# Cross attention and layer opening: softmax steps in halves, top-2 by minima, cross values of both batches in one matmul, another order of the tile

**Profile.** One profiled execution on the slowest core, in us unless ns is written; L12 is line 12 of the kernel. 1 busy time (PEld: TensorE's weight loads), 2 busy tenths in 40 slices (PEclk: granted clock), 3 DMA queues, 4 the chain that ended last, 5 costly groups with the idle time before them and its releaser, 6 DMA issues.

```text
span 434.8 us, 9413 instructions
## 1 busy us (share of the span) xinstructions
PE 394.0 (91%) x3624; PEld 273.7 (63%) x3624; DVE 347.0 (80%) x663; ACT 216.3 (50%) x550; POOL 319.9 (74%) x377
## 2 busy tenths in 40 slices
PE   0766799999999999999999898899999999999964
PEld 0563568688687787887886667565565554554543
DVE  2357698988898898889988989999999873873734
ACT  1657437457556476484574443645534444344230
POOL 4570378788788788787888987679899985784711
PEclk9956699999999999999999999999999999999969
DMA  8900000000000000000020025400000000000000
GB/s 288 408 3 2 2 1 3 0 2 2 2 2 2 2 2 2 3 2 2 2 93 8 2 58 187 145 2 3 0 2 0 2 3 0 6 7 2 13 0 24
DMA packets 5308, 13.94 MB, mean 32 GB/s; under 512 B 784, under 2 KB 1936, under 8 KB 5264
## 3 DMA queue, kind: packets, MB, share of 16 engines
q1 hardware_dynamic: 5264, 13.35, 8.9%
HBM read 12.83 MB, written 0.52 MB: 31 GB/s over the span
## 4 chain that ended last, share of the span: by engine, by line
PE 81%; DVE 7%; ACT 4%; POOL 3%; issue 2%; DMA 1%; POOLq 0%; DVEq 0%; SPq 0%; ACTq 0%
PE ps L798 23%; PE ps L564 7%; PE ps L592 6%; PE ps L594 5%; PE ps L593 5%; PE ps L533 4%; PE ps L499 4%; PE ps L790 4%; PE ps L667 3%; PE ps L624 3%; PE ps L600 3%; PE ps L871 2%; DVE gy L1310 2%; PE ps L521 2%; PE ps L876 2%
## 5 line engine op out<-in xcount | busy, mean ns | idle before, releaser
L1310 DVE TENSOR_TENSOR gy<-ps,gate 128x512 f32<-128x512 f32 x128 | 84.8, 683 | 10.0 <-PE ps L594 7.2
L1649 POOL TENSOR_TENSOR gy<-gy 128x512 f32<-128x512 f32 x62 | 81.7, 1317 | 12.4 <-DVE gy L1310 12.2
L1714 POOL TENSOR_TENSOR g_lo<-gy,g_hi 128x512 fp32r<-128x512 f32 x54 | 71.3, 1339 | 13.2 <-ACT g_hi L1141 12.7
L1583 DVE TENSOR_TENSOR gy<-ps,oT_all 128x512 f32<-128x512 f32 x84 | 54.4, 679 | 14.2 <-PE ps L790 14.0
L592 PE MATMUL ps<-wv_hi,srcT_hi 128*128 128x512 f32 x128 | 59.2, 463 | 4.3 <-DVE gy L1310 3.3
L1141 ACT ACTIVATE g_hi<-gy 128x512 fp32r<-128x512 f32 x54 | 33.8, 630 | 38.3 <-DVE gy L1583 27.7
L593 PE MATMUL ps<-wv_lo,srcT_hi 128*128 128x512 f32 x128 | 51.2, 400 | 0.0
L594 PE MATMUL ps<-wv_hi,srcT_lo 128*128 128x512 f32 x128 | 51.0, 398 | 0.0
L1651 POOL TENSOR_TENSOR gy<-gy 128x256 f32<-128x256 f32 x62 | 47.1, 760 | 4.9
L798 PE MATMUL ps<-g_lo,wo_hi 64*128 64x512 f32 x160 | 50.3, 626 | 0.0
L1714 POOL TENSOR_TENSOR g_lo<-x_att,g_hi 128x512 fp32r<-128x512 f32 x26 | 34.5, 1331 | 9.8 <-ACT g_hi L1141 9.8
(11 more groups left out here) (204 smaller groups left out, 851.9 us busy)
## 6 DMA issues: line engine op xcount, KB each, us to landing
oT_all<-in_Wv SPq DMA_DIRECT2D x8, 512.0 KB, 11.0
big_w<-in_Wo SPq DMA_DIRECT2D x8, 512.0 KB, 3.4
x_all<-in_x SPq DMA_DIRECT2D x1, 512.0 KB, 3.6
c_all<-in_ctx SPq DMA_DIRECT2D x1, 512.0 KB, 4.5
gy<-in_mask SPq DMA_DIRECT2D x1, 512.0 KB, 6.0
Wq_sb<-in_Wq SPq DMA_DIRECT2D x1, 512.0 KB, 6.7
Wk_sb<-in_Wk SPq DMA_DIRECT2D x1, 512.0 KB, 7.4
late_w<-in_const_sel SPq DMA_DIRECT2D x1, 512.0 KB, 3.6
```

What stands on the lines that cost most here:

```text
L1310: dve.tensor_tensor(gy[:, h % 4], Y[h % 2].rearrange("p (e n) -> p e n", e=E), gate[:, i % 2, 0, h, :].unsqueeze(2).broadcast_to([P, E, HD ...
L1583: dve.tensor_tensor(g_ring[(STEPS * hf + s) % RING], BC[s % 4], oT_all[:, 2 * quad + pair, hf * HTOK:(hf + 1) * HTOK], ALU.mult).then_inc( ...
L1649: pool.tensor_tensor(g[:, :, 0:4, :], g[:, :, 0:4, :], g[:, :, 4:8, :], ALU.add).then_inc(f_es.sem, 1)
L1714: pool.tensor_tensor(g_lo[:, q % 4, :], g_ring[(STEPS * hf + s) % RING], g_hi[:, q % 4, :].bitcast(F32), ALU.subtract).then_inc(p_lo.sem, 1)
```

**Old kernel.**

| quantity | value |
|---|---|
| time, median of 3 runs | 437.28 us (437.03 to 438.03) |
| profiled execution, time | 436.59 us |
| profiled execution, span | 434.8 us |
| PE busy | 394.0 us (91%) |
| DVE busy | 347.0 us (80%) |
| POOL busy | 319.9 us (74%) |
| ACT busy | 216.3 us (50%) |
| first gated value (`f_gate_value` of tile 0, head 0) starts | 53.49 us after the span's start |
| granted TensorE clock, mean of the span | 0.963 |

**Task.**

```python
x = x + xattn(layernorm(x), ctx, mask)     # 16 heads of 8, own layernorms of x and ctx inside
x = x + ffn(layernorm(x))

def xattn(x, kv, mask):
    q, (k, v) = ln(x) @ w_q, split(ln(kv) @ w_kv)
    attn = softmax(where(mask == 0, -1e9, q @ k.T * 8 ** -0.5))
    return (attn @ v) @ w_proj + b_proj

def gate(x, Wsel):                         # 16 heads, 8 experts, the best 2
    s = sigmoid(einsum('bsd,hed->bhse', x, Wsel))
    return s * one_hot(top_k(s, 2)).sum(-2)

def moe_attn(x):                           # 16 heads of 64, rotary q and k
    v = einsum('bsd,bhse,hedp->bhsp', x, gate(x, Wsel_v), Wv)
    o = softmax(q @ k.T / 8) @ v
    return einsum('bhsp,bhse,hepd->bsd', o, gate(x, Wsel_o), Wo)
```

**Change tried.**

- The opening's cross softmax works in halves of 8 heads: maximum, exponentials, transposes and copies each come in two steps. Tile 0 is a group by itself: its statistics, its reciprocal deviations (`x_rstd_one`), its projections and its scores come ahead of tile 1's. Centering in the opening moves from ScalarE to VectorE. The statistics of tiles 2 to 7 stand before the first maximum. Tile 0's gates are finished on VectorE (`g_gates_first`), not on GpSimd and ScalarE.
- The top-2 search runs on 1 + exp(-logit), smallest first, not on its reciprocal, the sigmoid; the reciprocal is then taken of the two found values alone (128x32 in place of 128x256).
- The cross values of a head are one matmul for both batches: the value tile has two column groups, each zero in the rows of the other batch, so one matmul with all 128 rows gives both. The result lies in one bank, heads split over the partition halves, and is transposed by four 64x64 matmuls. The rows of `w_proj` are permuted on the host to match.
- In the tiles, the copies of query blocks and values move from VectorE to ScalarE (`x_cut`), and every engine's calls stand in another order.
- The low parts of weight pieces are shared out otherwise: six on GpSimd, two on VectorE in tile 0; ScalarE rounds six and VectorE two.

```diff
...
-        x_v = sb("x_v", [P, XH, XD + 1])
+        x_v = sb("x_v", [P, XH, 2, XD + 1])
...
+        WV_DVE, WV_POOL = (6, 7), (0, 1, 2, 3, 4, 5)
+        ROUND_ACT, ROUND_DVE = (0, 1, 2, 3, 6, 7), (4, 5)
...
+            def x_ptrans(j, half=None):
+                r = at_room(j)
+                if half == 0:
+                    pe.wait_ge(xs_eh.sem, xs_eh.at(j))
+                else:
+                    pe.wait_ge(xs_e.sem, xs_e.at(j))
+                for k in range(8) if half is None else range(4 * half, 4 * half + 4):
                     mm = pe.transpose(r.X[:, P * k:P * k + P], r.p[:, 2 * k:2 * k + 2, :].rearrange(
                         "p h s -> p (h s)"), ident)
-                mm.then_inc(xs_pt.sem, 1)
+                mm.then_inc(xs_pth.sem if half == 0 else xs_pt.sem, 1)
...
             def x_values(j, half):
                 r = at_room(j)
-                if half == 0:
+                if opening(j) and half == 0:
+                    pe.wait_ge(xs_atth.sem, xs_atth.at(j))
+                elif opening(j) or half == 0:
                     pe.wait_ge(xs_att.sem, xs_att.at(j))
-                for k in range(XH // 2 * half, XH // 2 * (half + 1)):
-                    for b in range(2):
-                        h = (k + XH // 2 * b) % XH
-                        rows = slice(SEQ * b, SEQ * b + SEQ)
-                        mm = pe.matmul(x_o_bank(r, h)[rows, (XD + 1) * (h % 8):(XD + 1) * (h % 8 + 1)],
-                                       r.att[rows, h, :], r.v[rows, h, :], start=True, stop=True)
+                for h in range(XH // 2 * half, XH // 2 * (half + 1)):
+                    own, at = slice(SEQ * (h % 2), SEQ * (h % 2) + SEQ), 2 * (XD + 1) * (h // 2)
+                    mm = pe.matmul(r.X0[own, at:at + 2 * (XD + 1)], r.att[:, h, :],
+                                   r.vs[:, h, :], start=True, stop=True)
                 if half == 1:
                     mm.then_inc(xs_pv.sem, 1)
...
                 pe.wait_ge(xs_o.sem, xs_o.at(j))
-                pe.transpose(r.X1[:, 0:P], r.o[:, :, :].rearrange("p h d -> p (h d)"), ident).then_inc(xs_ot.sem, 1)
+                for a in range(2):
+                    own = slice(SEQ * a, SEQ * a + SEQ)
+                    for b in range(2):
+                        to = slice(SEQ * b, SEQ * b + SEQ)
+                        mm = pe.matmul(r.X1[own, to], r.o[own, to], ident[own, own], start=True, stop=True)
...
             def tile(i, d, g, x):
+                if x is not None:
+                    x_transpose(x)
                 f_value(i, 0)
+                if i > 0:
+                    f_project(i, 0)
                 f_value(i, 1)
                 if i > 0:
-                    f_project(i, 0)
                     f_project(i, 1)
-                if x is not None:
-                    x_transpose(x)
                 f_value(i, 2)
-                f_value(i, 3)
                 if x is not None:
                     x_project(x)
-                if g is not None:
-                    g_transpose(g)
+                f_value(i, 3)
                 if d is not None:
                     d_values(d, 0)
                     d_values(d, 1)
                     d_sums(d)
                 if g is not None:
-                    g_logits(g)
+                    g_transpose(g)
                 f_value(i, 4)
                 f_value(i, 5)
+                if g is not None:
+                    g_logits(g)
+                f_value(i, 6)
+                f_value(i, 7)
                 if x is not None:
                     x_scores(x, 0)
+                f_qtrans(i)
+                f_ktrans(i)
+                if x is not None:
                     x_scores(x, 1)
-                f_qtrans(i)
-                f_value(i, 6)
-                f_value(i, 7)
-                f_ktrans(i)
                 f_value(i, 8)
                 f_value(i, 9)
                 f_scores(i, 0)
...
             x_transpose(0)
+            x_project(0)
             x_transpose(1)
-            x_project(0)
-            x_project(1)
             x_scores(0, 0)
             x_scores(0, 1)
+            x_project(1)
             x_scores(1, 0)
-            x_ptrans(0)
+            x_ptrans(0, 0)
+            x_ptrans(0, 1)
             x_scores(1, 1)
             x_values(0, 0)
             x_values(0, 1)
             x_otrans(0)
             x_out(0)
+            x_ptrans(1, 0)
+            x_ptrans(1, 1)
             g_transpose(0)
             pe.wait_ge(loads["wsel"].sem, 16)
             g_logits(0)
+            x_values(1, 0)
+            x_values(1, 1)
             pe.wait_ge(loads["qk"].sem, 32)
             f_project(0, 0)
-            f_project(0, 1)
-            x_ptrans(1)
-            x_values(1, 0)
-            x_values(1, 1)
             x_otrans(1)
             x_out(1)
+            f_project(0, 1)
             pe.wait_ge(loads["idb"].sem, 16)
             tile(0, None, 1, 2)
...
+            def x_cut(j):
+                r = at_room(j)
+                act.wait_ge(xs_proj.sem, xs_proj.at(j))
+                q = r.X0[:, 2 * P:3 * P].rearrange("p (b s) -> p b s", b=2)
+                for k in range(4):
+                    act.activation(r.qd[:, :, k // 2, k % 2, :], q, ACT.Copy,
+                                   scale=head_block[:, k:k + 1]).then_inc(xs_cut.sem, 1)
+                for b in range(2):
+                    own = slice(SEQ * b, SEQ * b + SEQ)
+                    act.activation(r.v[own, :, b, 0:XD], r.X0[own, 0:P].rearrange("p (h d) -> p h d", d=XD),
+                                   ACT.Copy).then_inc(xs_cut.sem, 1)
...
             x_norm(0)
+            x_value_copy(0)
             x_norm(1)
-            round_wv(0, 4)
-            x_exp(0)
-            x_att_copy(0)
-            round_wv(4, 6)
+            round_wv(0)
+            round_wv(1)
+            round_wv(2)
+            round_wv(3)
+            x_exp(0, 0)
+            x_exp(0, 1)
+            x_att_copy(0, 0)
+            x_att_copy(0, 1)
+            x_exp(1, 0)
             x_ot_copy(0)
-            round_wv(6, 7)
+            x_exp(1, 1)
             x_keep(0)
-            round_wv(7, 8)
-            x_src(0)
+            x_att_copy(1, 0)
+            x_att_copy(1, 1)
             g_src(0)
             g_src_hi(0)
             g_logit(0)
             g_plus_one(0)
-            x_exp(1)
-            x_att_copy(1)
+            round_wv(6)
+            x_ot_copy(1)
+            round_wv(7)
+            x_keep(1)
             f_q_out(0)
             f_k_out(0)
-            x_ot_copy(1)
-            f_take_gates(0)
-            x_keep(1)
             x_center(2)
-            x_src(1)
             tile(0, None, 1, 2)
...
+                dve.wait_ge(xs_cut.sem, xs_cut.at(j))
+                dve.tensor_tensor(r.kT[:], r.X0[:, 3 * P:4 * P], keep_k[:, j, :], ALU.mult).then_inc(xs_qk.sem, 1)
+
+            def x_cut(j):
+
+                r = at_room(j)
+                dve.wait_ge(xs_proj.sem, xs_proj.at(j))
+                dve.tensor_tensor(r.kT[:], r.X0[:, 3 * P:4 * P], keep_k[:, j, :], ALU.mult).then_inc(xs_qk.sem, 1)
                 q = r.X0[:, 2 * P:3 * P].rearrange("p (b o s) -> p b o s", b=2, o=1)
                 dve.tensor_tensor(r.qd[:].rearrange("p b a h s -> p b (a h) s"), q.broadcast_to([P, 2, 4, SEQ]),
                                   head_block.rearrange("p (o h q) -> p o h q", o=1, q=1).broadcast_to([P, 2, 4, SEQ]),
-                                  ALU.mult).then_inc(xs_qk.sem, 1)
-                dve.tensor_tensor(r.kT[:], r.X0[:, 3 * P:4 * P], keep_k[:, j, :], ALU.mult).then_inc(xs_qk.sem, 1)
-                dve.tensor_scalar(r.v[:, :, 0:XD], r.X0[:, 0:P].rearrange("p (h d) -> p h d", d=XD), 1.0, None,
-                                  ALU.mult).then_inc(xs_qk.sem, 1)
-
...
-                if at(1):
+                if at(2):
                     dve.wait_ge(g_one.sem, g_one.at(g))
-                    dve.reciprocal(sg[:], lg_e[:]).then_inc(g_sig.sem, 1)
-                if at(2):
-                    dve.wait_ge(g_sig.sem, g_sig.at(g))
-                    dve.tensor_reduce(top[:, 0, :], sg[:], AX_X, ALU.max).then_inc(g_top.sem, 1)
...
+                    if k > 0 and at(k + 4):
+                        dve.reciprocal(top[:], top[:]).then_inc(g_sig.sem, 1)
...
+            def g_gates_first():
+
+                dve.wait_ge(g_top.sem, g_top.at(0))
+                dve.wait_ge(g_sig.sem, g_sig.at(0))
+                dve.tensor_tensor(oh1[:], oh1[:], wide(top[:, 0, :]), ALU.mult).then_inc(g_gate.sem, 1)
+                dve.tensor_tensor(oh2[:], oh2[:], wide(top[:, 1, :]), ALU.mult).then_inc(g_gate.sem, 2)
+                dve.wait_ge(g_gate.sem, g_gate.at(0))
+                dve.tensor_tensor(gate[:, 0].rearrange("p a h e -> p (a h) e"), oh1[:], oh2[:],
+                                  ALU.add).then_inc(f_gate.sem, 1)
...
             dve.wait_ge(loads["x"].sem, 16)
             dve.wait_ge(loads["ctx"].sem, 16)
-            x_stats(0, HEAD_TILES)
```

(129 more changed lines are left out.)

207 lines of the change are left out of this document (126 added, 81 removed).

**Outcome.** The kernel now needs 0.95% less time.

The changed kernel takes 433.46 us (median of 4 runs, 432.69 to 433.62), the kernel before 437.4 us beside it: the ratio is 0.9905, with a 95% interval of 0.9888 to 0.9922. That is 3.9 us faster, where 14.3 us were forecast (437.3 to 423); 433.46 lies outside the range of 417 to 430.

A forecast was written before the change was run, and what follows sets the result against it. The prediction took TensorE to bound the steady part and one dependent chain, much of it at half clock, the opening. Its sum was 437.3 - 5.5 (steady) - 9.5 (opening) + 1 (low parts) = 423.3 us; predicted 423, range 417 to 430.

The forecast's parts named there:

- The opening: Up to the first gated value: expected near 44 us, 9.5 us less than the 53.49 us read from the profile.
- 4 us up to the first logits: Opening: half the 1.97 us transpose hidden, 3.54 us values halved, start about 2 gained, statistics giving back about 1.5.
- 5 to 6 us behind them: Opening after the first logits: second tile's attention runs beside, only top-2 and three gate products remain; 5 to 6 us saved.
- The 4.33 us of both projections: Opening: old duration of both projections, taken as the level of a stretch at 1.2 GHz.
- the forecast 44: End of the opening: the first gated value was expected near 44 us.
- half of the transposes under the exponentials: Opening, cross softmax: half of the 1.97 us transpose was to hide under the exponentials.
- The steady tiles: Six tiles with cross attention: 1.0 us less TensorE time each, 6 us in all, of which 5.5 us was credited.
- The size of the values: Steady tiles: half as many cross value instructions should take about half of 2.04 us, 1.0 us less per tile.
- the transpose in four pieces costs about what one did: Steady tiles, cross output: splitting its transpose into four pieces was taken to add about no cost.
- TensorE bounds the steady part: Steady part: TensorE busy 29.7 of 30 us, VectorE 27.2, GpSimd 24.3, ScalarE 18.0; the new order should keep TensorE full.
- the low parts: Tile 0: low parts of three weight pieces run inside it and cost about 1 us.
- The way to slower, the clock,: Tile 0 wholly at 1.2 GHz: its 25 us of TensorE work costs about 16 more, near 439 us; slower had 0.04.

**Why the prediction was wrong.**

The kernel became 3.9 us faster (ratio 0.9905, 0.9888 to 0.9922), where 14.3 were forecast. The direction was right. By the sum of its terms the forecast was 14.0 us, and the profiled executions differ by 3.2: of the 10.8 us between, 7.1 are in the opening and the rest in the tiles and behind them. A tile is counted from its own first gated value to that of the next.

**The opening, forecast 9.5 us, measured 2.43 us (first gated value from 52.28 to 49.85 us).** This is the main cause of the small gain: TensorE did the changed opening at 1.2 GHz. The forecast took 4 us up to the first logits and 5 to 6 us behind them; the traces give 0.8 us (the product for the logits starts at 37.16 us, not 37.94) and 1.65 us. The step that failed was to price the steps of the opening by their old durations and to take the clock only as a risk of tile 0. The 4.33 us of both projections were read as their price at 1.2 GHz. They are not: the clock of the kernel before rose at 40.8 us, in the midst of them. The timeline of its TensorE shows both rates:

```profile
38.93 2.82 PE L564 MATMUL ps<-Wq_sb,srcT 128*128 128x512 f32 x4
41.58 1.88 PE L564 MATMUL ps<-Wk_sb,srcT 128*128 128x512 f32 x4
```

The changed opening ran on TensorE at 1.2 GHz from its first matmul to 44.3 us, while the old one had 2.4 GHz in 16.9 to 23.7 and 40.8 to 47.6 us. The first scores, which had to start early, did (14.65 us, not 17.02), and then took 4.96 us where they had 2.81; a projection took 3.71 us where full rate gives 1.88. What shows the cause is the run with matmuls that nobody reads ahead of the opening and in TensorE's waits. The clock was up in 6.6 to 16.8 us and from 33.9 us on, the first gated value came at 44.74 us, 5.1 us earlier, and the kernel took 428.4 us, in one run 424.1. Against the kernel before, 2.6 us of its gain lie ahead of the first logits and 5.0 behind them, where the clock was up. That it ends near the forecast 44 is in part luck: the forecast set out from 53.49 us, and 9.5 us less than the true 52.28 is 42.8.

The forecast also had the path behind the first logits wrong: only the top-2 and three gate products were to remain. In the changed kernel VectorE adds tile 1's residual in the middle of the top-2, and waits there for TensorE, which has tile 1's values, a projection and the output products to do first. VectorE's timeline:

```profile
45.48 0.29 DVE L1334 TENSOR_TENSOR x_s<-ps,x_s 128x128 f32<-128x128 f32 x1 [2.96 <-PE ps L577]
```

With that addition moved behind the gates, and a centering on ScalarE moved forward, the gates were ready 3.2 us earlier and the first gated value did not move (49.88 us): TensorE, at half rate up to 48.5 us in that run, ended last. The change to the first calls was itself good: with TensorE's old order of transposes, projections and scores the kernel took 436.8 us, and the first gated value came 3.0 us later.

Smaller errors sit in the same term. The old start was read as 53.49 us, which is head 1; head 0 was at 52.28, so 1.2 us of the forecast gain never existed. The halves of the softmax were to hide half of the transposes under the exponentials, about 1 us. The exponentials did end earlier (23.76 us, not 24.54), but TensorE's list has the scores of tile 1 ahead of the transposes; these waited for VectorE's copies and started the transposes at 25.61 us, later than the old 24.58.

Why the old opening was granted the full clock twice and the new one not is only partly settled. The old one got it at 16.9 us during unbroken work from 14.09 to 21.4 us. It was not the order of the first calls alone: with the old order put back into the changed kernel, 6.4 us of unbroken TensorE work from 17.2 to 23.7 us stayed at half rate. 16 matmuls ahead of the opening brought the clock up at 6.9 us, and it fell at 13.7 us, after a stretch in which TensorE had 3 us of work in 6.5; the kernel then took 433.47 us, the same as without them. The page "TensorE: Matmul & The Clock Gate" of the Trainium skill, section "What's actually happening", says that the throttled clock is the default state and that activity releases it. The runs here agree in part: the clock rose only behind work of TensorE, but work did not always raise it, as the 6.4 us above and 16.00 us busy of 16 at 0.50 (17 to 33 us, with the waits filled) show.

What its two stretches at full rate were worth to the kernel before, no trace shows. Its runs beside the experiments took 436.3 to 438.4 us where the mean granted clock was 0.959 to 0.963, the four at 0.983 took 438.8 to 439.2, and the three at 0.951 or 0.952 took 439.3 to 439.5. If the higher mean stands for missing records at half rate, as it does in the changed kernel, one stretch more or less at full rate was worth only 1 to 2 us to it. The larger part of the miss would then be not an advantage that the old opening had, but a rate that the forecast durations needed and the new opening did not get.

**The steady tiles, forecast 5.5 us over tiles 0 to 5, so 4.6 over tiles 1 to 5; measured there 3.3 us (tiles 2 to 4 from 29.9 to 29.2 us each).** The size of the values was right: from 2.04 to 1.11 us in the timeline. Two steps failed. First, "the transpose in four pieces costs about what one did": by duration it went from 0.28 to 0.46 us, but from start to start in TensorE's stream it went from 0.04 to 0.43 us, since the single one hid between matmuls. That leaves 0.5 us per tile of the 0.9. Second, "TensorE bounds the steady part" holds only up to a slack of half a microsecond, so that a cheaper transpose would not have given more. The timelines show it, ScalarE of the kernel before first:

```profile
131.43 1.03 ACT L960 ACTIVATE x_att<-ps 128x1024 f32<-128x1024 f32 x1 [0.29 <-PE ps L521]
132.35 3.39 ACT L1014 ACTIVATE p_f<-ps,f_mx 128x64 f32<-128x64 f32 x16
```

Then TensorE's transposes of these exponentials, before:

```profile
136.31 1.03 PE L634 MATMUL ps<-params,p_f 128*128 128x128 f32 x8
```

And the same two engines after the change:

```profile
129.22 1.03 ACT L1024 ACTIVATE x_att<-ps 128x1024 f32<-128x1024 f32 x1 [0.28 <-PE ps L547]
130.14 3.37 ACT L1079 ACTIVATE p_f<-ps,f_mx 128x64 f32<-128x64 f32 x16
...
133.56 1.09 PE L666 MATMUL ps<-params,p_f 128*128 128x128 f32 x8
```

Behind the cross transposes ScalarE copies them out and then does 16 exponentials, and TensorE's next transposes need the last of these. Before, they ended at 132.35 + 3.39 = 135.74 us and the transposes started 0.57 us later; after, they end at 133.51 and the transposes start 0.05 us later. The matmuls between the two groups of transposes are what became fewer, and the stretch could shrink by that slack and no further while ScalarE does the same work there. What shows it is the run with one transpose in place of the four products (it leaves the partition halves unexchanged): TensorE had less to do just there, waited 0.27 us for the exponentials, and the tile stayed at 29.20 us.

Put on the old kernel alone, the merged values gave 0.2 us per tile and 435.99 us in all; VectorE was then busy 28.65 us of 30. The other half microsecond came with the rest of the change: the smaller reciprocal and the copies moved to ScalarE, which leave VectorE at 26.00 of 30, and the new order of the calls. Which of them gave it was not tried.

**Tile 0, forecast +1 us for the low parts less 0.9 for the values, measured +1.5; tile 6, forecast nothing, measured +0.64 us.** The place was right for tile 0, the size was not. What the trace shows there is a late start of GpSimd. The low part of a weight piece stands on GpSimd ahead of the first expert sum. GpSimd's timeline after the change:

```profile
51.11 2.39 POOL L1838 TENSOR_TENSOR wv_lo<-oT_all,wv_hi 128x1024 fp32r<-128x1024 f32 x1
53.45 1.27 POOL L1801 TENSOR_TENSOR gy<-gy 128x512 f32<-128x512 f32 x1
```

The first sum starts 3.6 us behind the first gated value, where it was 54.26 - 52.28 = 2.0 us, and VectorE waits 2.17 us for GpSimd at 61.03 us. When VectorE gave the statistics that stand ahead of that piece earlier (the run with the two waits removed), its wait there was 1.6 us and tile 0 took 28.53 us. Tile 6 has no cross attention, so it gets nothing from the merged values; which part of the new order costs it 0.64 us was not tried. The 0.33 us more in tile 7 and behind it is not explained either.

**The way to slower, the clock,** was named for the wrong stretch: in the changed kernel the clock was up from 44.3 us on, before tile 0 began, and it was the opening that ran at half rate. Its price was worked out beside 4.33 us that stand for a mixture of both rates, so no run shows it.

**What to carry to other kernels.**

A step on TensorE has two prices, at full and at half rate, and a stage with waits in it can get the other one when it is rearranged: price a new opening at half rate, ask of each old duration at which rate it was taken (4.33 us here was a mixture), and read the rate from durations of equal instructions where the clock column has no record. Before crediting TensorE work that is removed, look at the engine that runs beside it in that stretch and how long before TensorE it ends; that slack, here 0.57 us in one stretch of the tile, caps the gain there. A small instruction's cost is its start-to-start time in the stream, so replacing one by several can cost more than their durations tell.

**What the runs showed of the hardware.**

- The clock column reads 1.00 where the trace has no record: in the changed kernel 14 to 44 us read 1.00, while 16 score products took 1.93 us in place of 1.06. With 16 matmuls placed ahead, the same stretch read 0.50 with the same durations.
- Matmuls that nobody reads, ahead of the opening and in TensorE's waits, made the kernel 5.1 us faster by the medians (428.36 against 433.46 us, ratios to the kernel before 0.9751 and 0.9905); those ahead of it alone changed nothing (433.47 us). The clock still fell from 16.8 to 33.9 us, in a stretch in which TensorE showed 16.00 us busy of 16. Time and mean granted clock of its runs went together: 429.82 us at 0.966, 428.4 us at 0.974, 424.1 us at 0.986.
- A reciprocal of 128x256 on VectorE took 1.74 us where most other operations of that shape took 0.41 to 0.55 us; one of 128x64 took 0.55 us.
- A product with 128 rows, 64 weight columns and 18 moving columns took about the time of one with 64 rows and 9 columns: 32 instructions 1.11 us, 64 instructions 2.04 us.
- Four products of 64x64 (8 instructions) in place of one 128x128 transpose took 0.43 us from start to start where the transpose took 0.04, though the durations were 0.46 and 0.28 us.
